# Expert rows scattered plainly into four copies, summed at the end

**Trace summary.** One profiled execution on the slowest core, in us unless ns is written; L12 is line 12 of the kernel. 1 busy time (PEld: TensorE's weight loads), 2 busy tenths in 40 slices (PEclk: granted clock), 3 DMA queues, 4 the chain that ended last, 5 costly groups with the idle time before them and its releaser, 6 DMA issues.

```text
span 1685.9 us, 28449 instructions
## 1 busy us (share of the span) xinstructions
PE 1244.5 (74%) x5632; PEld 954.1 (57%) x5632; DVE 904.8 (54%) x4054; ACT 668.4 (40%) x1648; POOL 1088.2 (65%) x866
## 2 busy tenths in 40 slices
PE   0036699999999999998298888888888888888100
PEld 0026466666666666664187666667666766666100
DVE  8682375444455555744555555555555555555244
ACT  7422575445554556653043333333333333333000
POOL 0403257666666567777668888888888888888500
PEclk9999796666666669976599999999999999999655
DMA  7909612222222122232767777777777777777698
GB/s 251 220 3 299 198 57 80 71 72 73 70 72 70 62 70 83 83 82 85 156 114 112 109 108 110 113 108 111 112 109 109 112 110 108 110 112 100 120 280 264
DMA packets 212873, 197.43 MB, mean 117 GB/s; under 512 B 21822, under 2 KB 197537, under 8 KB 212847
## 3 DMA queue, kind: packets, MB, share of 16 engines
q0 software_dynamic: 78640, 87.23, 31.1%
q1 hardware_dynamic: 134207, 109.92, 23.5%
HBM read 88.98 MB, written 108.08 MB: 117 GB/s over the span
## 4 chain that ended last, share of the span: by engine, by line
DMA 46%; PE 26%; POOL 10%; issue 7%; DVE 7%; ACT 2%; SPq 1%; POOLq 1%; DVEq 0%; ACTq 0%
DMA yk<-rows,dcur 40%; POOL lists L532 8%; PE O L1259 4%; PE X L1276 3%; PE X L1235 3%; DMA out<-hin 3%; PE U L1301 2%; PE V L1301 2%; PE U L1245 2%; DMA h<-in_x 2%; PE O L1260 2%; DVE h L631 2%; PE V L1335 1%; PE V L1334 1%; POOL hin L514 1%
## 5 line engine op out<-in xcount | busy, mean ns | idle before, releaser
L558 POOL DMA_INDIRECT yk<-rows,dcur x392 | 612.5, 1563 | 136.2 <-issue 60.0
L1400 PE MATMUL U<-kv 96*128 96x256 f32 x1568 | 387.2, 390 | 124.1 <-issue 88.5
L532 POOL DMA_INDIRECT lists<-rows,slots x360 | 355.8, 988 | 176.6 <-issue 106.3
L1400 PEld LDWEIGHTS U<-kv 96*128 96x128 f32 x1568 | 283.4, 191 | 196.8 <-issue 166.4
L1161 ACT ACTIVATE kv<-wd 128x192 f32 x196 | 71.0, 362 | 410.1 <-PE O L1410 410.1
L947 DVE CAST dcur<-dest 128x2 uint32<-128x2 f32 x196 | 33.4, 170 | 266.4 <-DMA yk<-rows,dcur 266.4
L1410 PE MATMUL O<-kv 128*128 128x192 f32 x784 | 159.9, 325 | 0.7 <-DVE kv L940 0.7
L1157 ACT ACTIVATE kv<-X 96x512 f32<-96x512 f32 x196 | 116.1, 592 | 87.3 <-issue 48.1
L1410 PEld LDWEIGHTS O<-kv 128*128 128x128 f32 x784 | 138.6, 190 | 10.8 <-issue 1.0
L950 DVE TENSOR_SCALAR rows<-O,wcur 128x192 f32<-128x192 f32 x392 | 144.2, 409 | 0.0
L1389 PE MATMUL X<-ident,kv 128*96 128x128 f32 x784 | 118.8, 275 | 27.3 <-issue 27.2
(11 more groups left out here) (206 smaller groups left out, 2008.5 us busy)
## 6 DMA issues: line engine op xcount, KB each, us to landing
kv<-lists SPq DMA_DIRECT2D x196, 209.0 KB, 2.9
yk<-zero SPq DMA_DIRECT2D x36, 480.0 KB
wall<-yk SPq DMA_DIRECT2D x36, 480.0 KB, 5.0
h<-in_x SPq DMA_DIRECT2D x12, 768.0 KB, 6.5
out<-hin SPq DMA_DIRECT2D x35, 240.0 KB, 5.2
yk<-rows,dcur POOLq DMA_INDIRECT x392, 3.6
lists<-rows,slots POOLq DMA_INDIRECT x360, 2.5
lists<-pad SPq DMA_DIRECT2D x16, 209.0 KB, 6.3
```

What stands on the lines that cost most here:

```text
L532: pool.indirect_dma_start(out=lists, out_offset=bass.IndirectOffsetOnAxis(ap=slots[u][:, j, k:k + 1], axis=0), in_=rows[u][:, j, :], in_of ...
L558: pool.indirect_dma_start(out=yk[r % 2], out_offset=bass.IndirectOffsetOnAxis(ap=dcur[r][:, t:t + 1], axis=0), in_=yb[r][:, t, :], in_offs ...
L1400: last = mm(U[r % 2][:, m * BLK:(m + 1) * BLK], wac[r % 2][:, (2 * m + k) * HID:(2 * m + k + 1) * HID], xT[r % 2][:, k, :], start=(k == 0) ...
```

**Starting point.**

| | before |
|---|---|
| time, median of 3 | 1646.33 us (1644.68 to 1647.35) |
| span of the profiled execution | 1685.9 us |
| TensorE / VectorE / ScalarE / GpSimd busy | 1244.5 / 904.8 / 668.4 / 1088.2 us |
| moved by DMA | 197.43 MB, mean 117 GB/s |
| chain that ended last | DMA 46%, of the span 40% in `yk<-rows,dcur` |

**Computes.**

```python
scores = softmax(xt @ gate_w + gate_b)            # 16 experts
# the 4 best of 8 groups, then the 4 best experts in them
w_full = zeros(T, 16); w_full[t, idx] += scores[idx] * 2.5
up  = silu(einsum('td,edh->teh', xt, Wu) + bu)
gt  = einsum('td,edh->teh', xt, Wg) + bg
act = up * gt * w_full[:, :, None]
y   = einsum('teh,ehd->td', act, Wd) + w_full @ bd
y   = y + (silu(xt @ sWu + sbu) * (xt @ sWg + sbg)) @ sWd + sbd
h   = h + y
```

**Modification.**

`yk` becomes one array of four copies. The row of a list now carries, for each expert, the place of the result: which of the row's four picks this expert is, times the number of rows, plus the row's number. No two list rows have the same place, so the scatter writes without adding, does not wait for the block two before, and nothing is zeroed. Padding rows and empty blocks get spare places of their own. The numbering of the kept rows changes, so that one partition's five rows of a chunk are contiguous in a copy (3,840 bytes) and in the output. The last stage loads four copies and makes four additions a chunk.

```diff
-ROWLEN = D + E + 1
+ROWLEN = D + 2 * E
+COPIES = TOP * TOK
+SPARE = (E + 4) * BLK
...
-        yk = [nc.dram_tensor(f"yk{q}", [TOK + BLK, D], f32, kind="Internal").ap() for q in range(2)]
+        yk = nc.dram_tensor("yk", [COPIES + SPARE, D], f32, kind="Internal").ap()
...
-            sp.wait_ge(s["zero_ready"], 1)
-            zeros = zero[:, :].unsqueeze(1)
-            with sp.Fori(0, CHUNKS) as c:
-                for q in range(2):
-                    sp.dma_start(yk[q][bass.ds(c * (TPC * 128), TPC * 128), :].rearrange("(p j) d -> p j d", j=TPC),
-                                 zeros.to_broadcast([128, TPC, D])).then_inc(s["zeroed"], 16)
-            for q in range(2):
-                sp.dma_start(yk[q][TOK:TOK + BLK, :].rearrange("(p j) d -> p j d", j=BT2), zeros.to_broadcast([128, BT2, D]))\
-                    .then_inc(s["zeroed"], 16)
+            sp.wait_ge(s["pad_ready"], 2)
+            for i in range(4):
+                lo = E * ROOM + i * BLK
+                sp.dma_start(lists[lo:lo + BLK, :].rearrange("(t p) d -> p t d", p=128), pad[:, :, :]).then_inc(s["ends"], 16)
...
+                    sp.dma_start(lists[lo:lo + BLK, ROWLEN - 1:ROWLEN].rearrange("(t p) d -> p t d", p=128),
+                                 last[:, i, :].unsqueeze(2)).then_inc(s["ends"], 16)
...
+            copies = yk[0:COPIES, :].rearrange("(q p t) d -> p q (t d)", q=TOP, p=128)
+
             def load_y(c, u):
-                for q in range(2):
-                    sp.dma_start(yin[u][:, q, :, :], yk[q][bass.ds(c * (TPC * 128), TPC * 128), :].rearrange("(j p) n -> p j n", p=128))\
-                        .then_inc(s[f"yl{u}"], 16)
+                sp.dma_start(yin[u].rearrange("p q j n -> p q (j n)"), copies[:, :, bass.ds(c * (TPC * D), TPC * D)])\
+                    .then_inc(s[f"yl{u}"], 16)
...
-            pool.wait_ge(s["zeroed"], 16 * 2 * (CHUNKS + 1))
             with pool.Fori(0, BLOCKS // 4) as i:
                 for r in range(4):
                     wait_reg(pool, "b_y", 4 * i + r)
 
-                    wait_alone(pool, s[f"ysc{(r + 2) % 4}"], YSC * (i + (2 if r >= 2 else 1)))
                     for t in range(BT2):
-                        pool.indirect_dma_start(out=yk[r % 2], out_offset=bass.IndirectOffsetOnAxis(ap=dcur[r][:, t:t + 1], axis=0),
-                                                in_=yb[r][:, t, :], in_offset=None, compute_op=ALU.add)\
-                                                    .then_inc(s[f"ysc{r}"], 16)
+                        pool.indirect_dma_start(out=yk, out_offset=bass.IndirectOffsetOnAxis(ap=dcur[r][:, t:t + 1], axis=0),
+                                                in_=yb[r][:, t, :], in_offset=None).then_inc(s[f"ysc{r}"], 16)
...
+                v.tensor_tensor(nth[:, :, :].rearrange("p j (e k) -> p (j e) k", k=TOP), hflat, _bc(iota[:, 0:TOP], 1, TPC * E), ALU.mult)\
+                    .then_inc(s["nth_done"], 1)
+                wait(dve, "nth_done", c)
+                v.tensor_reduce(copy_of[:, :, :], nth[:, :, :].rearrange("p j (e k) -> p j e k", k=TOP), AX.X, ALU.add)\
+                    .then_inc(s["copy_done"], 1)
+                wait(dve, "copy_done", c)
+                v.scalar_tensor_tensor(out=rows[u][:, :, D + E:D + 2 * E], in0=copy_of[:, :, :], scalar=float(TOK),
+                                       in1=_bc(tok[:, bass.ds(c * TPC, TPC)], 2, E), op0=ALU.mult, op1=ALU.add)
                 wait(dve, "slots_done", c - 1)
-                v.tensor_copy(rows[u][:, :, D + E], tok[:, bass.ds(c * TPC, TPC)])
...
-            after(v.tensor_scalar(tabri[:, :], tabr[:, :], float(E * ROOM), None, ALU.min))
+            after(v.tensor_tensor(tabri[:, :], tabr[:, :], blkend[:, :], ALU.min))
...
-                v.tensor_copy(dest[r][:, :], xb[r][:, :, D + E])
+                v.tensor_copy(dest[r][:, :], xb[r][:, :, bass.ds(D + E + e, 1)].rearrange("p t o -> p (t o)"))
...
-                dve.wait_ge(s[f"yl{u}"], 32 * it)
-                v.tensor_tensor(fin[u][:, :, :], yin[u][:, 0, :, :], h[:, bass.ds(c * (TPC * D), TPC * D)].rearrange("p (j d) -> p j d", d=D),
-                                ALU.add).then_inc(s[f"pair_done{u}"], 1)
-                dve.wait_ge(s[f"pair_done{u}"], it)
+                dve.wait_ge(s[f"yl{u}"], 16 * it)
+                v.tensor_tensor(fin[u][:, :, :], yin[u][:, 0, :, :], resident(c), ALU.add).then_inc(s[f"pair_done{u}"], 1)
+                v.tensor_tensor(yin[u][:, 1, :, :], yin[u][:, 1, :, :], yin[u][:, 2, :, :], ALU.add).then_inc(s[f"pair_done{u}"], 1)
+                dve.wait_ge(s[f"pair_done{u}"], 3 * it - 2)
+                v.tensor_tensor(fin[u][:, :, :], fin[u][:, :, :], yin[u][:, 3, :, :], ALU.add).then_inc(s[f"pair_done{u}"], 1)
+                dve.wait_ge(s[f"pair_done{u}"], 3 * it)
                 v.tensor_tensor(fin[u][:, :, :], fin[u][:, :, :], yin[u][:, 1, :, :], ALU.add)\
                     .then_inc(s[f"fin_done{u}"], 1)
```

More of the change, by code:

```diff
@@ L90, in tower @@
         tok = sb("tok", [128, TILES])
-        spare = sb("spare", [128, BT2])
-        zero = sb("zero", [128, D])
+        spare = sb("spare", [128, BT2, E])
+        last = sb("last", [128, 4, BT2])
         earlier = sb("earlier", [128, 128], bf16)
@@ L98, in tower @@
         blki = sb("blki", [1, BLOCKS])
+        blkend = sb("blkend", [1, BLOCKS])
         pad = sb("pad", [128, BT2, ROWLEN])
@@ L203, in tower @@
         prod = sb("prod", [128, TPC, E * TOP])
+        nth = sb("nth", [128, TPC, E * TOP])
+        copy_of = sb("copy_of", [128, TPC, E])
         gm = sb("gm", [128, TPC, G])
@@ L240, in tower @@
         bcur = [sb(f"bcur{u}", [128, 2]) for u in range(4)]
-        YW = 2 * TPC * D
-        yin = [wall[:, u * YW:(u + 1) * YW].rearrange("p (q j n) -> p q j n", q=2, j=TPC) for u in range(2)]
+        YW = TOP * TPC * D
+        yin = [wall[:, u * YW:(u + 1) * YW].rearrange("p (q j n) -> p q j n", q=TOP, j=TPC) for u in range(2)]
         fin = hin
@@ L252, in tower @@
         score_d = nc.dram_tensor("score_d", [128, 128], f32, kind="Internal").ap()
-        lists = nc.dram_tensor("lists", [E * ROOM + BLK + 4 * 128, ROWLEN], f32, kind="Internal").ap()
-        yk = [nc.dram_tensor(f"yk{q}", [TOK + BLK, D], f32, kind="Internal").ap() for q in range(2)]
+        lists = nc.dram_tensor("lists", [E * ROOM + 4 * BLK + 6 * 128, ROWLEN], f32, kind="Internal").ap()
+        yk = nc.dram_tensor("yk", [COPIES + SPARE, D], f32, kind="Internal").ap()
         row0_d = nc.dram_tensor("row0_d", [1, STEPS], u32, kind="Internal").ap()
@@ L264, in tower @@
             wgtb_ready gh_mm gh_copied at_mm at_copied gate_mm gate_ready bt_scaled""".split()
-        names += "fills pad_ready pads table tables_set zero_ready zeroed".split()
+        names += "fills pad_ready pads ends table tables_set".split()
         names += "gath0 gath1 scat0 scat1 xl0 xl1 xl2 xl3 ysc0 ysc1 ysc2 ysc3 yl0 yl1 st0 st1".split()
@@ L281, in tower @@
             ei_done=1, ehit_done=1, picked_done=1, wf_done=1,
-            pos_mm=1, row_done=1, carry_done=1, prod_done=1, slots_done=1,
+            pos_mm=1, row_done=1, carry_done=1, prod_done=1, slots_done=1, nth_done=1, copy_done=1,
             wT_tp=1, wT_done=1, up_mm=2, su_done=2, ac_done=2, y_mm=3, h_done=1)
@@ L386, in _ @@
                 (tok[:, :], a["c_tok"]),
-                (spare[:, :], a["c_spare"]),
+                (spare[:, :, :], a["c_spare"]),
+                (last[:, :, :], a["c_last"]),
                 (base[:, :], a["c_base"]),
                 (blki[:, :], a["c_blki"]),
+                (blkend[:, :], a["c_blkend"]),
                 (earlier_in[:, :], a["c_earlier"]),
@@ L418, in _ @@
             sp.dma_start(kidx[:, :], row0_d.rearrange("a (p i) -> (a p) i", i=2)).then_inc(s["kidx_in"], 16)
-            sp.wait_ge(s["zero_ready"], 1)
-            zeros = zero[:, :].unsqueeze(1)
-            with sp.Fori(0, CHUNKS) as c:
-                for q in range(2):
-                    sp.dma_start(yk[q][bass.ds(c * (TPC * 128), TPC * 128), :].rearrange("(p j) d -> p j d", j=TPC),
-                                 zeros.to_broadcast([128, TPC, D])).then_inc(s["zeroed"], 16)
-            for q in range(2):
-                sp.dma_start(yk[q][TOK:TOK + BLK, :].rearrange("(p j) d -> p j d", j=BT2), zeros.to_broadcast([128, BT2, D]))\
-                    .then_inc(s["zeroed"], 16)
+            sp.wait_ge(s["pad_ready"], 2)
+            for i in range(4):
+                lo = E * ROOM + i * BLK
+                sp.dma_start(lists[lo:lo + BLK, :].rearrange("(t p) d -> p t d", p=128), pad[:, :, :]).then_inc(s["ends"], 16)
+            sp.wait_ge(s["ends"], 64)
+            for i in range(4):
+                lo = E * ROOM + i * BLK
+                with nc.allow_non_contiguous_dma(reason="one number of each row"):
+                    sp.dma_start(lists[lo:lo + BLK, ROWLEN - 1:ROWLEN].rearrange("(t p) d -> p t d", p=128),
+                                 last[:, i, :].unsqueeze(2)).then_inc(s["ends"], 16)
```

(31 more changed lines are left out.)

**Outcome.** Faster: a run takes 8.1% less time than it did.

The kernel takes 1515.47 us after the change (1509.35 to 1521.49, four executions) against 1646.84 before: a ratio of 0.919, with the 95% interval 0.914 to 0.925. The profiled execution of after is 1521.49 us long, its span 1519.2 us.

What follows compares the result with a forecast made beforehand. It took the accumulating scatter to bound the expert stage before, TensorE after, and transfers to bound the end. Terms of -96, +46, -5 and +2 us sum to -53 us, so 1593 us, range 1562 to 1632.

Steps and rivals of the forecast that it cites:

- Gain of the expert stage: Expert stage: a block falls from 3.69 to 3.2 us, TensorE's 3.05 and a little waiting; 96 us gained over 196 blocks.
- Pace before: Expert stage: the accumulating scatter, 1563 ns of GpSimd, two per block, and the wait for the one two blocks earlier set 3.69 us.
- The end: Last stage: bound by transfers, 44.2 MB read and written instead of 26.5, additions hidden; 46 us lost.
- the transfer theory: Last stage with two of four copies: bound by bytes moved, 26.5 MB at about 330 GB/s, so 78 to 88 us.
- Zero fill: Opening: the fill ends around 190 us under a short chain of small loads and gathers; its removal gives 5 us back.
- routing: Chunk stage: three more VectorE operations per chunk, where it waits for TensorE anyway; 2 us lost.
- The way to end slower: Expert stage: TensorE, packed closer, gets the 0.65 clock, 4.7 us a block, kernel about 1890 us; chance of slower 0.08.

**Why the prediction was right in direction and wrong in size.**

The forecast was 1593 us, in a range of 1562 to 1632; the kernel takes 1515.5. The main cause of the gain is that an indirect scatter that adds into memory cost GpSimd 1563 ns for 128 rows, and a plain one costs 973 ns. With a 0.30 us gap before each of a block's two scatters, that made 3.7 us a block on GpSimd, more than TensorE, the next busiest engine of the stage, needed. With the plain scatter GpSimd needs 2.5 us, TensorE becomes the limit at 2.82 us, and the expert stage of 196 blocks falls from 748.5 to 566.4 us. With only the addition put back (and its zero fill) the stage took 747.6 us, though the wait for the earlier scatter stayed out; with only the wait put back it took 565.7 us.

**Gain of the expert stage: the step that failed.** The forecast took 3.2 us a block after the change, TensorE's 3.05 us of busy time and a little waiting, and so 96 us of gain. It measured 2.82 us, and 182 us. The difference of 0.38 us over 196 blocks is 74 of the 86 us by which this term was too small. The whole forecast missed by 78 us: between the two traces the expert stage, the end and the opening together are 146 us shorter, while the medians are 131 us apart; the rest lies in the chunk stage, which differs between executions.

The busy time of an engine that waits is not its floor. In the timeline of TensorE before, a block's transposes (X) count as busy for 0.60 us, and the next up and gate projections (U) come after a pause, here of 0.48 us:

```profile
1203.27 0.60 PE L1389 MATMUL X<-ident,kv 128*96 128x128 f32 x4
1204.36 1.97 PE L1400 MATMUL U<-kv 96*128 96x256 f32 x8 [0.48 <-issue]
1206.16 0.81 PE L1410 MATMUL O<-kv 128*128 128x192 f32 x4
```

After the change the transposes last 0.60 us too, but the next projections start 0.43 us after they do:

```profile
1104.36 0.60 PE L1404 MATMUL X<-ident,kv 128*96 128x128 f32 x4
1104.79 1.89 PE L1415 MATMUL U<-kv 96*128 96x256 f32 x8
```

So the end of a group, some 0.16 us in this profile, lies under the next group where that does not wait, and counts as busy time of its own where it does. The projections after a pause also took 1.80 us to the start of the down projection (O), and 1.73 us without one. Together that is the difference between 3.05 us of busy time a block before and 2.82 us after. The trace of before held the answer. While its first blocks ran ahead of the scatters, the chain of waits had this:

```profile
847.97 1.73 PE U L1400 x8
849.70 0.65 PE O L1410 x4
850.35 0.44 PE X L1389 x4
850.79 1.73 PE U L1400 x8
```

From one up projection to the next are 2.82 us, the pace of after to the hundredth. With the 3.69 us a block of the forecast's own reading, 196 x (3.69 - 2.82) would have been 171 us of gain. The Trainium skill, Perfetto Trace Analysis, Identifying the Most-Contended Engine, warns that the matmul busy share does not tell how close TensorE is to its limit, because matmuls are pipelined. This case agrees that it does not, with 3.05 us busy a block against a pace of 2.82 us; but the page speaks of instructions that look smaller in the trace, and here the busy time looked larger where there were waits.

**Pace before: half right.** The forecast named the wait of a block for the scatter of two blocks earlier beside the scatter's own time. Only the scatter's own time counted. The chain of waits put 40% of the span down to that DMA; but the gap before a scatter was 0.30 us with the wait and 0.30 us without. The first adding scatter of the stage, with none ahead of it, took 1.61 us already. What a plain scatter would cost, taken from the one into the lists at 988 ns, was right to 15 ns.

**The end: right in size, its mechanism not settled.** The forecast was 46 us longer and it measured 43. It held the end to be bound by transfers, with the additions hidden. The additions are not hidden: a buffer's store must land before its next additions, and four of them (4.5 us) stand on the chain of waits in each turn of two chunks. With only two copies loaded and added, the end took 101.9 us where the transfer theory gave 78 to 88, and the DMA engines were 80% busy. Four copies put two more additions (2.2 us) and a longer landing of the store (8.1 us median instead of 5.6) into each turn, nine turns in all, some 42 us where the two ends differ by 38. But that store is issued behind a load of twice the bytes, and with four copies the DMA engines were 93% busy at 334 GB/s in the middle of the end. So the transfers may still set most of it; no run separated them from the additions. The agreement of 46 with 43 does not show the mechanism and is in part luck.

**Zero fill small, as forecast; routing not separated.** With a fill of the old size put back, the gather under it took 4.76 us instead of 2.83. The forecast gave 5 us to the missing fill; about 2 us were found. The opening is 5 to 8 us shorter in every changed kernel, with a fill or without. Two small constants were added to the load list, so the large expert weights are issued at other places among the input loads; that this is the cause was only read from the order of the loads, not tried. The three more VectorE operations a chunk were forecast at 2 us. The chunk stage took 665 to 720 us over all traces, in the main by the granted clock; at a like clock, 0.71 to 0.72, it took 717 and 720 us in two changed kernels and 707 and 713 us in the two profiles of before. So the operations may have cost more than 2 us, 4 to 13 if the whole difference is theirs; no run separated them.

**The way to end slower did not come.** The forecast feared that TensorE, packed closer, would get the clock of 0.65 that it had in the chunk stage. Busy 100% of the time, it kept a granted clock of 1.00 through the expert stage.

**What to carry to other kernels.**

An indirect scatter that adds can cost the issuing engine far more than a plain one (here 1563 ns against 973); where each result can have a place of its own, separate copies and a later sum pay if what they add at the end is smaller than the issue time saved (here 43 us paid for 182). To find the next limit once a bottleneck goes, take the engine's pace from a stretch in which it did not wait, such as the start of the stage, not its busy time divided by the work. A releaser named ahead of an instruction is no wait if the gap is the same where nothing is waited for.

**What the runs showed of the hardware.**

The addition also loaded the DMA engines. The queue of GpSimd's indirect transfers moved 90.04 MB in both kernels, in 78,640 packets and 31.1% of 16 engines' span with the addition, and in 41,008 packets and 16.6% without: 96 more packets for each of the 392 scatters of 128 rows.

```profile
q0 software_dynamic: 78640, 90.04, 31.1%
```

```profile
q0 software_dynamic: 41008, 90.04, 16.6%
```

The first line is the adding scatter without the wait, the second the kernel after (packets, MB, share). In the expert stage the DMA engines were 74% busy with it and 52% without.
